# Products of high parts first, and a wait for each low part where it is needed

## What was changed

`product` is replaced by three functions: one issues all products of high parts of a unit, one those of a high part with the low part of the right operand, one those with the low part of the left operand. Each unit now waits for high parts first, issues its products of high parts, waits for one low part, issues its products, waits for the other, and issues the last. The number of matmuls and of weight loads is the same. The transposes of the probabilities (`turn_prob`) wait for each row of probabilities ahead of each transpose, where one wait for the last row stood ahead of them all. The lists of steps are unchanged. The units for the gate, the base product and the experts, left out here, are rewritten in the same way, and `project` for queries waits for xqT's and wq's parts like the part shown for keys, once for each of its two heads.

```diff
-            def product(to, lhs, rhs, first=True, last=True):
-                for n, (a, b) in enumerate(((HI, HI), (HI, LO), (LO, HI))):
-                    mm = pe.matmul(to, lhs[a], rhs[b], start=first and n == 0,
-                                   stop=last and n == 2)
+            def high_products(to, factors, first=True):
+                for n, (lhs, rhs) in enumerate(factors):
+                    pe.matmul(to, lhs[HI], rhs[HI], start=first and n == 0, stop=False)
+
+            def rhs_low_products(to, factors):
+                for lhs, rhs in factors:
+                    pe.matmul(to, lhs[HI], rhs[LO], start=False, stop=False)
+
+            def lhs_low_products(to, factors, last=True):
+                for n, (lhs, rhs) in enumerate(factors):
+                    mm = pe.matmul(to, lhs[LO], rhs[HI], start=False,
+                                   stop=last and n == len(factors) - 1)
                 return mm
...
                 if what == "k":
+                    factors = [(parts(wk_parts, k),
+                                parts(xnT, k, slice(half * CH, (half + 1) * CH)))
+                               for k in range(KT)]
+                    pe.wait_ge(wk_hi, g + 1)
+                    pe.wait_ge(x_hi, QT + TC * (half + 1))
+                    high_products(to, factors)
+                    pe.wait_ge(x_lo, QT + TC * (half + 1))
+                    rhs_low_products(to, factors)
                     pe.wait_ge(wk_lo, g + 1)
-                    pe.wait_ge(x_lo, QT + TC * (half + 1))
-                    for k in range(KT):
-                        mm = product(to, parts(wk_parts, k),
-                                     parts(xnT, k, slice(half * CH, (half + 1) * CH)),
-                                     first=k == 0, last=k == KT - 1)
+                    mm = lhs_low_products(to, factors)
                 else:
-                    pe.wait_ge(x_lo, QT)
+                    load = 2 * g + half
                     for n in range(2):
+                        factors = [(parts(wq_part(load), slice((n * KT + k) * D,
+                                                               (n * KT + k + 1) * D)),
+                                    parts(xqT, k)) for k in range(KT)]
+                        head = to[:, n * SQ:(n + 1) * SQ]
+                        pe.wait_ge(x_hi, QT)
+                        if u == 0 and n == 0:
+                            pe.wait_ge(wq0_hi, 1)
+                        else:
+                            pe.wait_ge(wq_hi, load + 1)
+                        high_products(head, factors)
+                        pe.wait_ge(x_lo, QT)
+                        rhs_low_products(head, factors)
                         if u == 0 and n == 0:
                             pe.wait_ge(wq0_lo, 1)
                         else:
-                            pe.wait_ge(wq_lo, 2 * g + half + 1)
-                        for k in range(KT):
-                            at = (n * KT + k) * D
-                            mm = product(to[:, n * SQ:(n + 1) * SQ],
-                                         parts(wq_part(2 * g + half), slice(at, at + D)),
-                                         parts(xqT, k),
-                                         first=k == 0, last=k == KT - 1)
+                            pe.wait_ge(wq_lo, load + 1)
+                        mm = lhs_low_products(head, factors)
                 mm.then_inc(proj_done, 1)
...
             def project_v(w):
                 to = take_bank("v", w)
-                pe.wait_ge(wv_lo, w // V_UNITS + 1)
-                if w < V_UNITS:
-                    pe.wait_ge(x_lo, QT + 2 * (w + 1))
                 for n in range(2):
                     t = 2 * (w % V_UNITS) + n
-                    for k in range(KT):
-                        mm = product(to[:, n * 2 * D:(n + 1) * 2 * D],
-                                     parts(xnT, k, slice(t * P, (t + 1) * P)),
-                                     parts(wv_parts, k), first=k == 0, last=k == KT - 1)
+                    factors = [(parts(xnT, k, slice(t * P, (t + 1) * P)), parts(wv_parts, k))
+                               for k in range(KT)]
+                    rows = to[:, n * 2 * D:(n + 1) * 2 * D]
+                    pe.wait_ge(wv_hi, w // V_UNITS + 1)
+                    if w < V_UNITS:
+                        pe.wait_ge(x_hi, QT + t + 1)
+                    high_products(rows, factors)
+                    pe.wait_ge(wv_lo, w // V_UNITS + 1)
+                    rhs_low_products(rows, factors)
+                    if w < V_UNITS:
+                        pe.wait_ge(x_lo, QT + t + 1)
+                    mm = lhs_low_products(rows, factors)
                 mm.then_inc(v_done, 1)
...
             def score(n):
                 g, t = divmod(n, ST)
-                if t == 0:
-                    pe.wait_ge(rot_lo, g * UNITS + 3)
-                if t == TC:
-                    pe.wait_ge(rot_lo, g * UNITS + 4)
+                units = g * UNITS + (3 if t < TC else 4)
+                if t in (0, TC):
+                    pe.wait_ge(rot_hi, units)
+                if n == 0:
+                    pe.wait_ge(x_lo, XT)
...
-                    mm = product(row[:, at // n_keys, :] if t == TC else row[:, at:at + n_keys],
-                                 parts(qT[:, g % 2], slice(t * P, (t + 1) * P)),
-                                 parts(kT[:, g % 2], slice(at, at + n_keys)))
+                    to = row[:, at // n_keys, :] if t == TC else row[:, at:at + n_keys]
+                    factors = [(parts(qT[:, g % 2], slice(t * P, (t + 1) * P)),
+                                parts(kT[:, g % 2], slice(at, at + n_keys)))]
+                    high_products(to, factors)
+                    if t in (0, TC) and at == 0:
+                        pe.wait_ge(rot_lo, units)
+                    rhs_low_products(to, factors)
+                    mm = lhs_low_products(to, factors)
                 mm.then_inc(scored, 1)
...
             def turn_prob(c):
                 found, _ = blocks(c)
                 half = CHUNKS[c % NC][0]
-                pe.wait_ge(p_normed, c // NC * ST + (ST if half else TC))
                 to = take_bank("pt", c)
                 for j, first, at, n in found:
                     tiles = to[:, at:at + n].rearrange("p (r t i) -> p t r i", r=RH, i=RI)
                     for t in range(first, TC * half + TC):
+                        pe.wait_ge(p_normed, c // NC * ST + t + 1)
                         mm = pe.matmul(tiles[:, t - first, :, :],
                                        prob_row(t)[:, j * P:(j + 1) * P],
                                        ident[:, :], is_transpose=True)
...
+                if k in (0, EARLY) and h:
+                    pe.wait_ge(ctx_lo, h)
+                values = g // 2 * V_UNITS + 2 * (half + 1)
                 if k in (0, EARLY):
-                    pe.wait_ge(v_lo, g // 2 * V_UNITS + 2 * (half + 1))
-                    if h:
-                        pe.wait_ge(ctx_lo, h)
-                pe.wait_ge(p_lo, c + 1)
+                    pe.wait_ge(v_hi, values)
+                pe.wait_ge(p_hi, c + 1)
                 found, _ = blocks(c)
-                for j, first, at, n in found:
-                    queries = attended[:, :].rearrange("p (r q) -> p r q", r=RH)
-                    mm = product(queries[:, :, (first - TC * half) * RI:P],
-                                 parts(v[:, g // 2 % 2], j, slice(g % 2 * D, (g % 2 + 1) * D)),
-                                 parts(probT[:, c % PARTS], slice(at, at + n)),
-                                 first=j == 0, last=j == TC * half + TC - 1)
+                queries = attended[:, :].rearrange("p (r q) -> p r q", r=RH)
+                for part in range(PRODUCTS):
+                    if part == 1:
+                        pe.wait_ge(p_lo, c + 1)
+                    if part == 2 and k in (0, EARLY):
+                        pe.wait_ge(v_lo, values)
+                    for j, first, at, n in found:
+                        to = queries[:, :, (first - TC * half) * RI:P]
+                        values_of = parts(v[:, g // 2 % 2], j,
+                                          slice(g % 2 * D, (g % 2 + 1) * D))
+                        probs = parts(probT[:, c % PARTS], slice(at, at + n))
+                        if part == 0:
+                            high_products(to, [(values_of, probs)], first=j == 0)
+                        elif part == 1:
+                            rhs_low_products(to, [(values_of, probs)])
+                        else:
+                            mm = lhs_low_products(to, [(values_of, probs)],
+                                                  last=j == TC * half + TC - 1)
                 mm.then_inc(pv_done, 1)
...
             def project_out(n):
                 g, r = divmod(n, RH)
-                pe.wait_ge(ctx_lo, 2 * g + 2)
+                rows = [(summed_out[:, t, :],
```

(72 more changed lines are left out.)

## The computation

```python
xn = _layernorm(x)
q = xn @ Wq + bq                    # 32 heads of 128
k = xn @ Wk + bk                    # 8 groups of 128
v = xn @ Wv + bv
q, k = _rope(q, pos), _rope(k, pos)
scores = jnp.einsum('bgrsd,bgtd->bgrst', qg, k) / jnp.sqrt(D)
probs = jax.nn.softmax(jnp.where(causal, scores, lowest), axis=-1)
ctx = jnp.einsum('bgrst,bgtd->bgrsd', probs, v)
attn = ctx @ Wo + bo
base = xn @ W_base.T + b_base
moe = jnp.einsum('ner,ne,eor->no', xn @ A, gate_weights(xn), B) * 2.0
return x + attn + base + moe
```

## The kernel as it stood

| | before |
|---|---|
| time, median of 3 runs | 362.88 us (362.75 to 363.14) |
| time of the profiled execution | 363.4 us |
| its span, slowest core | 361.3 us (all cores 358.3 to 361.3) |
| TensorE matmul busy | 338.5 us (94%), 2113 instructions |
| TensorE weight load busy | 303.8 us (84%), 2113 instructions |
| VectorE busy | 275.5 us (76%) |
| ScalarE busy | 189.4 us (52%) |
| GpSimd busy | 202.9 us (56%) |
| share of TensorE in the chain of work that ended last | 89% |

### One profiled run, no edit

How to read it: one execution, slowest core, us unless ns; L and a number is a source line. 1 busy time by engine, 2 the same in 40 slices (tenths; PEclk the granted TensorE clock), 3 DMA queues, 4 the chain that set the end, 5 groups by cost and what they waited for, 6 DMA issues and landing times.

```text
span 361.3 us, 5907 instructions; the slowest of 8 cores (358.3 to 361.3 us)
## 1 busy us (share of the span) xinstructions
PE 338.5 (94%) x2113; PEld 303.8 (84%) x2113; DVE 275.5 (76%) x579; ACT 189.4 (52%) x372; POOL 202.9 (56%) x136
## 2 busy tenths in 40 slices
PE   0578999999999999999999999999999999998996
PEld 0567998898988998898989998898989898996784
DVE  2686688987987868777896888677887788678752
ACT  2376345565465545545645637454635556565450
POOL 0246847584394646863594538754684449745440
PEclk9989999999999999999999999999999999999999
DMA  7933314022122011241031011241050103721101
GB/s 171 321 106 97 114 55 145 2 91 76 39 87 90 31 58 23 96 146 60 0 117 59 31 59 58 66 141 58 0 175 32 59 3 87 204 89 29 58 2 58
DMA packets 12972, 28.84 MB, mean 80 GB/s; under 512 B 1552, under 2 KB 1808, under 8 KB 12944
## 3 DMA queue, kind: packets, MB, share of 16 engines
q1 hardware_dynamic: 12944, 28.47, 24.9%
HBM read 27.94 MB, written 0.52 MB: 79 GB/s over the span
## 4 chain that ended last, share of the span: by engine, by line
PE 89%; DVE 6%; ACT 2%; DMA 1%; issue 1%; POOL 0%; SPq 0%; ACTq 0%
PE ring L1011 39%; PE attended L1011 14%; PE scores L1011 13%; PE summed_out L1011 12%; PE ring L1097 8%; DMA wo_raw<-in_xq 1%; DVE crossed L820 1%; DVE gate L895 1%; DVE prob L846 1%; PE scores L1028 1%; ACT prob L675 1%; DVE rot L817 1%; PE summed_out L1028 1%; ACT xnT L613 0%; DVE gate L884 0%
## 5 line engine op out<-in xcount | busy, mean ns | idle before, releaser
L860 DVE TENSOR_TENSOR probT<-ring,probT 128x512 fp32r<-128x512 f32 (+1 forms) x80 | 49.9, 634 | 39.9 <-ACT probT L613 39.9
L560 POOL TENSOR_TENSOR rot<-rot,crossed 128x512 f32<-128x512 f32 x31 | 41.8, 1350 | 56.5 <-DVE crossed L820 56.5
L613 ACT ACTIVATE probT<-ring 128x512 fp32r<-128x512 f32 (+1 forms) x80 | 42.2, 547 | 57.6 <-PE ring L1097 57.6
L1011 PE MATMUL attended<-probT,v 128*128 128x512 f32 (+3 forms) x288 | 64.3, 354 | 0.0
L700 ACT ACTIVATE prob<-prob,row_max 128x128 f32<-128x128 f32 (+3 forms) x64 | 49.5, 774 | 25.3 <-DVE row_max L846 25.1
L1011 PE MATMUL scores<-kT,qT 128*128 128x512 f32 (+4 forms) x288 | 60.8, 346 | 2.1 <-DVE row_max L846 2.1
L1011 PEld LDWEIGHTS scores<-kT,qT 128*128 128x128 f32 x288 | 47.4, 189 | 7.6 <-DVE row_max L846 2.2
L531 POOL TENSOR_TENSOR wq_parts<-wq_raw,wq_parts 128x1024 fp32r<-128x1024 f32 x15 | 37.1, 2473 | 28.5 <-ACT wq_parts L613 28.5
L854 DVE TENSOR_SCALAR prob<-prob,row_inv 128x128 f32<-128x128 f32 (+3 forms) x64 | 49.1, 767 | 2.3
L1011 PE MATMUL ring<-xqT,wq_parts 128*128 128x256 f32 x360 | 48.3, 293 | 2.6 <-POOL wq_parts L538 2.6
L1011 PEld LDWEIGHTS attended<-probT,v 128*128 128x128 f32 x288 | 45.3, 189 | 6.2 <-DVE probT L860 2.1
(11 more groups left out here) (101 smaller groups left out, 408.5 us busy)
## 6 DMA issues: line engine op xcount, KB each, us to landing
wq_raw<-in_wq SPq DMA_DIRECT2D x14, 512.0 KB, 3.8
wo_raw<-in_wo SPq DMA_DIRECT2D x28, 256.0 KB, 2.7
prob<-in_x SPq DMA_DIRECT2D x4, 512.0 KB, 9.1
wk_raw<-in_wk SPq DMA_DIRECT2D x8, 256.0 KB, 3.2
wv_raw<-in_wv SPq DMA_DIRECT2D x4, 512.0 KB, 4.5
cos_sin<-in_tables SPq DMA_DIRECT2D x2, 512.0 KB, 9.6
wq_raw<-in_wbase SPq DMA_DIRECT2D x2, 512.0 KB, 4.0
wq_raw<-in_wo SPq DMA_DIRECT2D x2, 512.0 KB, 3.4
```

Of the source, the lines that this page charges most:

```text
L560: pool.tensor_tensor(rot[:, u % ROT, :], rot[:, u % ROT, :], crossed_row(u), ALU.add).then_inc(rotated, 1)
L613: return act.activation(to, source, ACT.Copy)
L860: dve.tensor_tensor(probT[:, c % PARTS, LO, 0:n], bank("pt", c)[:, 0:n], probT[:, c % PARTS, HI, 0:n].bitcast(f32), ALU.subtract)\
L1011: mm = pe.matmul(to, lhs[a], rhs[b], start=first and n == 0, stop=last and n == 2)
```

## On the chip

The edit saved 0.52% of the run time.

With the change the kernel took 361.21 us (median of 4, 360.54 to 361.70), against 363.01 us before in the same comparison: ratio 0.9948, 95% interval 0.9929 to 0.9968. Ten more executions in a later comparison took 362.11 us (360.95 to 362.93) against 363.02 us: ratio 0.9977, interval 0.9965 to 0.9988.

What follows compares the result with a forecast made beforehand. The prediction took TensorE's order to bound the kernel, with gains only at the start and end. Its terms, -1.1 - 0.3 - 0.2 = -1.6 us, led to 361.4 us, range 359.8 to 363.4 us.

Steps and rivals of the forecast that it cites:

- The forecast's own sum: Whole kernel: 1.1 us less at the start, 0.3 and 0.2 us less near the end, -1.6 us in all.
- The first product starts 1.35 us earlier.: First projection: products of high parts start at about 13.5 us, not 14.88, without waiting 2.65 us for GpSimd's low part.
- The 24 products take 5.46 us either way, what follows hangs mostly on TensorE, and 1.1 us of the 1.35 reach the middle.: Start: projection length unchanged; transposes of x and two more projections follow TensorE, so 1.1 us is passed to the end.
- In the middle the change gives nothing, since PE never idles.: Middle: PE is busy for all 40.00 us of the stretch, low parts are there before TensorE, so no gain.
- The end gives 0.3 us at four transposes and 0.2 us at the last attended values.: Near the end: weight loads' waits of 0.41 us for the last normalized row and 0.27 us for VectorE's low part shrink.
- Met waits cost nothing.: Added waits, above all 208 ahead of transposes: already met ones show no cost, 109 against 110 ns per transpose.
- the forecast's strongest way to a slower kernel: Waits ahead of transposes or inside units delay weight loads: 10 ns for each of about 450, 4.5 us, so 365.8 us.

## Review

### Why the prediction was right, and where it was not

The prediction said 361.4 us, and the kernel took 361.21 us in 4 executions and 362.11 us in 10 more, against 363.0 us before. The main cause of the gain is that TensorE no longer waits for low parts where it had no other work: at the start, in the last group, and a little in the middle. On cores whose clock drops once, the kind that set the time before, the mean span fell from 360.5 or 360.6 us to 358.3 or 358.4 us. With the new order in the first projection alone such a core spans 1.2 us less, with it in the last group alone 0.7 us less (0.52 us by the traces), and the middle gives 0.37 us by the traces. The measured time gained less than these 2.2 us, 1.8 and 0.9 us, because an earlier start also puts more cores into low stretches of the clock, and by the time the start is not the largest part: with the whole start changed alone the kernel took 362.90 us, with the last group alone 362.42 us, against 363.08 us, and with both 362.19 us against 363.02 us. The forecast's own sum, 1.6 us less, gives 361.3 us. That it came within 0.2 us of the first comparison is partly luck: it left out some 0.6 us of gain on such cores and all of the loss to the clock.

- *The first product starts 1.35 us earlier.* Right to 0.01 us: it came 3.45 us behind the first transpose of x on all 8 cores, and 4.80 us before.
- *The 24 products take 5.46 us either way, what follows hangs mostly on TensorE, and 1.1 us of the 1.35 reach the middle.* The size is right for the cores that bound the kernel (1.2 us), but for cores at the full clock it was 0.6 us. The step that failed is that what follows hangs on TensorE. The next transposes of x came 9.1 to 10.1 us behind the first one before, when TensorE was done with the projection; now they wait for ScalarE's normalized rows and come at 8.85 us on every core. On three cores of the profiled kernel TensorE was done early enough to wait 0.4 to 0.75 us for them. Nor do the products take 5.46 us on every core: on five cores of the kernel before the projection took 4.3 to 4.9 us, since its last products ran at the full rate, and on the others 5.3 us. The Trainium skill says in "TensorE: Matmul & The Clock Gate", section "What's actually happening", that the low clock is the default state and activity releases it. By that rule an early start is slow work, and the traces agree: on the slowest core after the change 24 products of 256 columns took 5.3 us from 13.57 us on (six times four, every 0.21 us) and take 2.9 us in the middle.
- *Not foreseen: more of the low clock at the start.* Behind TensorE's wait of 1.8 to 2.1 us for x many cores run a part of the second projection at a granted clock of 0.50 (1.2 GHz). In the kernel before these were 3.5 to 4.2 of 8 cores per execution, with the whole change 5.5 and 6.8, with the first projection changed alone 7.1. On the median core the second projection then takes 3.64 us instead of 2.95. So the mean over all cores fell by only 0.2 us with the first projection alone.
- *Missing in the sum: other low parts at the start.* The second projection waited for GpSimd's low part of its weights, 0.56 us on cores at the full clock (1.67 us behind the transposes, 1.11 after), and the V and K units for x, 0.25 us. The fifth scores gave 0.2 us of that back, where TensorE waits for VectorE's row maxima.
- *In the middle the change gives nothing, since PE never idles.* Wrong by 0.37 us. A full PE row hides short waits, for its matmuls' ends are modelled. The weight loads had them; this is the row of the kernel before that shows one, in its timeline:

```profile
75.99 0.53 PEld L1011 LDWEIGHTS attended<-probT,v 128*128 128x128 f32 x3 [0.18 <-DVE probT L860]
```

and in its waits, where these are 9 in all:

```profile
PEld attended L1011 <- DVE probT L860: 2.1, 9, 0.3
```

  After the change this wait is in no row of PEld, and each group is 0.05 us shorter. With only the start and the last group changed the middle kept its 260.44 us. So the middle groups give the 0.37 us; that it is this wait and no other unit of them wasn't tested apart.
- *The end gives 0.3 us at four transposes and 0.2 us at the last attended values.* The sum is right, 0.52 us with the last group changed alone, but not all of its terms. By the starts of TensorE's rows the four transposes, with the output products ahead of them, give 0.2 us and not 0.3, the last attended values the 0.2, and 0.12 us come from attended values some 4 us ahead of those, which the sum did not have.
- *Met waits cost nothing.* Right. 208 of them ahead of transposes, and nothing else changed, left the middle at 260.43 us (260.48 before) and twelve transposes at 1.31 us. The waits inside the units weren't tested apart, but with all of them the middle is shorter and not longer; so the forecast's strongest way to a slower kernel, 10 ns for each added wait, is out.
- *Not foreseen: a second stretch at the low clock.* Once PE has waited 1.8 us for the gate's arithmetic in the last group, the clock falls to 0.50 for some 3.4 us on some cores, which costs such a core 1.7 us with the whole change (360.1 against 358.3 us). It was in none of the 58 executions of the kernel before whose cores are on record, in none of the first comparison of the whole change, and in 9 of 10 of the second. It takes back nearly 1 us of the median, and is what sets the two comparisons apart, 0.9948 and 0.9977; why one had it and the other had not isn't known. With the first projection alone, or all but it, it set the time in 7 and 8 of 10 executions, and nothing of the gain was left (ratios 1.0002 and 1.0003).

What stays open: how a changed start makes the second stretch possible. Every kernel with a part of the start changed and the full wait had it in some execution (first projection alone, whole start alone, all but the first projection, start and last group, whole change), and no kernel with the old start had it: none of 464 cores of the kernel before, none of 80 with the last group changed alone, none of 64 with 208 more waits. So a changed start is enough, and the new order in the last group is neither needed nor enough. The instructions around the stretch are the same before and with the first projection alone, which had it on 12 cores of 80; what differs is when TensorE comes there. With the wait cut from 1.78 to 1.56 us no core of 48 had it, but that kernel also has another instruction there. The same section of the Trainium skill says that the hardware looks at activity in windows that run free and don't start with the kernel. By that the place where a wait falls would matter as much as its length; the runs agree in that cores with stretches equal to 0.01 us differ in when their clock falls, but no run here moved a wait without changing something else.

### What to carry to other kernels

Where a sum of products waits for parts that come one behind the other, order the products by the arrival of what they read; a wait that is already met cost nothing here, so there is no reason to gather waits ahead of the unit. Look for what that can give in the weight loads' waits, and at the start and the end, not in PE's busy time. And price an earlier start of TensorE at the clock of that moment, and look for what stands behind it, here ScalarE's rows: what begins earlier may run at half the rate or end in another wait, and a wait of some 2 us further on can be followed by a drop of the clock, on one core of eight, which is enough to set the time.

### What the runs showed of the hardware

- The granted clock column isn't the whole story at the start. On the slowest core after the change it shows 1.00 from 13.6 to 19 us, while products of 256 columns start every 0.21 us there and every 0.12 us in the middle.
- After the change eight cores with the same program and the same start (first transpose to the next transposes: 8.85 to 8.87 us on all) had between 16.1 and 17.8 us to the first K projection; the three cores that were first there, at 16.1 us, are those with a mean clock of 1.000.
- Two small VectorE instructions of the gate (128x8 elements) took 3.5 us together, from 329 us on, where ones of 128x16 and 128x2 just ahead of them took 0.17 us each. With one instruction of 128x16 in their place, which took 1.13 us, the next two took the time: 2.63 us where they had taken 0.49. GpSimd was at work on its 1.3 us and 2.4 us subtractions in that time in both, and the 3.5 us ended within 0.1 us of the second; that it is the cause wasn't tested.
